# Query projections of a cross-attention stack with the activations stationary: six of eleven, in split fp32r products

## The chip, the cores and the metric

One Trainium2 chip, eight cores, one batch element to each core; no core talks to another. The metric is the device time of the slowest core, in microseconds.

## The reference, cut to what matters

Four blocks follow each other on x (112 rows of 512). L0 and L3 are latent attention blocks, L1 holds two cross-attentions (L1a, L1b) with 16 heads of 128 and a learned bias key and value each, L2 is a cross-attention with 16 heads of 32; each of L0, L1, L2 and L3 ends in an MLP of width 2048. What the change touches is the query of L1:

```python
def _cross_attention(q_in, kv_in, wq, bq, wk, bk, wv, bv, wo, bo, bias_k, bias_v):
    qh = (q_in @ wq + bq).reshape(b, q_len, H, K)
    kh = (kv_in @ wk + bk).reshape(b, t, H, K)
    vh = (kv_in @ wv + bv).reshape(b, t, H, K)
    ...
    logits = jnp.einsum('bqhk,bthk->bhqt', qh, kh) / scale
    weights = jax.nn.softmax(logits, axis=-1)
    ctx = jnp.einsum('bhqt,bthk->bqhk', weights, vh).reshape(b, q_len, H * K)
    return ctx @ wo + bo
```

with q_in the layer norm of x (h below), 112x512, and wq 512x2048.

## The kernel before, in words

**Groups, chunks, units.** Work is cut into eleven head groups g of 512 output columns: g = 0 is L0, 1 to 4 are L1a, 5 to 8 are L1b, 9 is L2, 10 is L3. A group has four chunks c of 128 columns; in L1 a chunk is one head. A weight unit is 128x2048 fp32 (1 MB): `("q", g)`, `("k", g)`, `("v", g)`, `("o", g)`, and `w1`, `w2` of the MLPs. Units live in 12 slots of SBUF (`raw`; `wsp` is the same memory as fp32r).

**Split products.** Keys, values, outputs and the second MLP matrix are computed from high and low parts: `mm3` (L552 to L556) issues high x high, high x low and low x high as three fp32r matmuls. The parts are made by a `split` item in two halves: ScalarE writes the rounded high part into a second slot (L742), VectorE subtracts it and leaves the low part in the unit's own slot (L883). Queries and the first MLP matrix are plain fp32 products: `query` (L590 to L604) takes the weights straight from `raw` as the stationary side, 128x128 at a time, with hT (h transposed, 128 x 4 x 112) moving. The chunks land transposed, two in bank T_B and two in bank Q_B; ScalarE moves each to `q_raw` with bias and scale (`query`, L783 to L791), and VectorE makes a high and a low part of each (`queries`, L937 to L943).

**One order for all engines.** `make_plan` writes a single list, PLAN. Each engine walks it and executes its own part of each item, in order, so an item that waits holds up everything that follows it on that engine. SP walks the list of units in the order of their first use and loads each as soon as the slot that `place_units` gave it is free. POOL issues small DMAs.

**A group of L1** is written by `head_attention(g, ...)`. For each chunk c: the scores of c + 1; `turn` of c (three transposes of the normalised rows into T_B, one eviction by ScalarE); exponentials and `norm` of c + 1; the keys of chunk c of group g + 1; `out` of c - 1; `pv` and `attended` of c; then weight halves, and behind chunk 2 the query of group g + 1, behind chunk 3 its first scores. The values of group g + 1 are put behind chunks 0, 1 and 3 (for g = 1, where they run one ahead, behind 0 and 1). Six queries are issued this way: g + 1 = 2, 3, 4 and 6, 7, 8. Those of 1 and 5 are issued in `boundary`, behind the layer norm, those of 0, 9 and 10 elsewhere.

**Banks.** The users of T_B are listed in `T_USERS` in plan order (`query` and `turn`); each waits until the user ahead of it has been evicted (`bank_free` with `tq_free`). A query of four chunks releases T_B after its first two evictions. `Q_USERS` does the same for Q_B; in L1 no `turn` uses Q_B.

**The clock.** `warm` items issue products of the identity matrix at the layer norms.

Of the kernel before, what the change touches and what calls it, by code (L numbers as in the profile page):

```python
# [28 lines left out]
P = 128  # L29
KC = D // P  # L30
LP = LC + 1
LX = LP + LQ
GC = 4
GF = GC * P
WT = KC * GF
MU = 2048 // GF
# [54 lines left out]
def make_plan():  # L91
# [13 lines left out]
    def put(*items):  # L105
        plan.extend(items)

    def both(unit):
        return [("split", unit, piece) for piece in (0, 1)]

    def split(unit, pieces=(0, 1)):
        put(*[("split", unit, i) for i in pieces])
# [22 lines left out]
    def head_attention(g, unit_ahead, between=(), keys_ahead=0, values_ahead=0):  # L135

        more = g + 1 in OF[g].groups
        for c in range(GC):
            if c < GC - 1:
                put(("scores", g, c + 1))  # L140
            put(("turn", g, c))
            if c < GC - 1:
                put(("exps", g, c + 1), ("norm", g, c + 1))
            if c == 0 and g - 1 in OF[g].groups:
                split(("v", g + 1), (1,))
            if c == GC - 1 and unit_ahead:
                split(unit_ahead, (1,))
            if c + keys_ahead < GC and ("keys", g + 1, c) not in between:
                put(("keys", g + 1, c + keys_ahead))
            if c > 0:  # L150
                put(("out", g, c - 1))
            put(("pv", g, c), ("attended", g, c))
            if c < 2:
                split(("o", g), (c,))
            if c == 2 and unit_ahead:
                split(unit_ahead, (0,))
            if more:
                if c == 2:
                    put(("query", g + 1), ("other queries", g + 1))
                if c == 3:  # L160
                    put(("scores", g + 1, 0), ("exps", g + 1, 0), ("norm", g + 1, 0))
                    split(("v", g + 2), (0,))
                if c + (c == 2) + values_ahead < 3 or (c == 3 and values_ahead == 0):
                    put(("values", g + 1, min(c, 2) + values_ahead))
            elif c == 3 and OF.get(g + 2) and OF[g + 2].kind == "bias":
                split(("v", g + 2))
        put(*between, ("out", g, GC - 1))
# [36 lines left out]
                       [v_1[0], ("keys", 1, 1)], [v_1[1], ("keys", 1, 2)], [("keys", 1, 3)], [("values", 1, 0)]], [("values", 1, 1)])  # L204
    boundary(0, [("values", 1, 2)])
    mlp(0, [("k", 2)])
    boundary(1, [("keys", 2, 0)], [*both(("v", 2)), ("query", 1), *first_scores(1), ("values", 2, 0)])

    head_attention(1, ("k", 3), (), 1, 1)
    for g in (2, 3):  # L210
        head_attention(g, ("k", g + 2))
    head_attention(4, ("k", 6), [("values", 5, 0)])
    boundary(2, [("values", 5, 1)], [("query", 5), *first_scores(5), ("values", 5, 2)])
    for g in (5, 6, 7):
        head_attention(g, ("k", g + 2))
    head_attention(8, None, [("keys", 9, 3)])
# [126 lines left out]
    elif _item[0] == "fc1":  # L343
        S_USERS.append(_item)
WARM = {("start", 0): 12, ("norm", 7): 12, **{("norm", i): 4 for i in (0, 1, 2, 3, 4)}, **{("h", i): 3 for i in range(8)}}
T_USERS = [i for i in PLAN if i[0] in ("query", "turn")]
Q_USERS = [i for i in PLAN if i[0] == "query" or (i[0] == "turn" and len(i) == 4)]
TURNED, _n = {}, 0
for _item in PLAN:
# [12 lines left out]
def program(nc, ctx_d, xt_d, x_d, w_d, vec_d, rows_d, value_rows_d, mask_int_d, mask_bool_d, out_d):  # L362
    with ExitStack() as st:
# [3 lines left out]
        def sem(name):  # L367
# [8 lines left out]
        V = sb("V", [P, 2, 4, GF])  # L376
        Q = sb("Q", [P, 2, GC * LQ], F32R)
        O = sb("O", [P, 2, 2, LQ], F32R)
        turned = sb("turned", [P, 4, 4 * LQ])
        hidden = sb("hidden", [P, 2, 4 * GC, LQ], F32R)  # L380
        prob = sb("prob", [P, 8, LX])
        flat = prob[:].rearrange("p h t -> p (h t)")
# [5 lines left out]
        z = flat[:, q_at + 4 * LQ + D:q_at + 4 * LQ + 2 * D]  # L388
        value_rows = flat[:, 4 * LX + 440:4 * LX + 440 + 2 * GF].rearrange("p (a f) -> p a f", a=2)
        x = sb("x", [P, D])  # L390
        xb = sb("xb", [P, D])
        brow = sb("brow", [P, 2, D])
        hT = sb("hT", [P, KC, LQ])
# [25 lines left out]
        w_split, k_split, q_hi, q_split, s_low, s_rden, s_prob, o_split, x_split = (  # L419
            sem(n) for n in ("weights_split", "keys_split", "query_hi", "query_split", "lowest", "reciprocals",  # L420
                             "probs", "attended_split", "x_split"))
        variance, powered = sem("variance"), sem("reciprocal_deviation")
        added, residual, n_stat, normed, h_dve, g_hi, g_split, prepared, mask_clear, masks = (
            sem(n) for n in ("added", "residual_prepared", "norm_step", "normed", "turned_h_high_half", "gelu_hi", "gelu_split",
# [48 lines left out]

        def tq_free(item, half):

            return (q_out, GC * NTH[item] + 2 * (half + 1)) if item[0] == "query" else turn_done(item, half)

        def half_bank(banks, c):
# [72 lines left out]
        def _(pe):  # L551
# [36 lines left out]
                last.then_inc(v_mm, 1)  # L588

            def query(item, g):  # L590
                w = raw_of(("q", g)).rearrange("p (k f) -> p k f", k=KC)
                if g == 0:
                    pe.wait_ge(xt_in, 16)
                bank_free(tq_free, T_USERS, item, 1, 0)
                bank_free(tq_free, Q_USERS, item, 1, 1)
                for c in range(GC):
                    for k in H_ORDER:
                        pe.wait_ge(*in_raw(("q", g), k // 2))
                        if g in QUERY_NORM:
                            h_ready(QUERY_NORM[g], k)  # L600
                        last = pe.matmul(half_bank((T_B, Q_B), c), w[:, k, c * P:(c + 1) * P], hT[:, k, :],  # L601
                                         start=k == H_ORDER[0], stop=k == H_ORDER[-1])
                    if c % 2 == 1:
                        last.then_inc(q_mm, 1)  # L604

            def scores(item, g, c, part=0):
                L, slot = OF[g], CHUNK[g, c] % KRING
# [101 lines left out]
            for item in PLAN:  # L709
                if item[0] == "keys":  # L710
                    keys(item, *item[1:])
                elif item[0] == "values":
                    values(item, *item[1:])
                elif item[0] == "query":
                    query(item, *item[1:])
                elif item[0] == "scores":
                    scores(item, *item[1:])
                elif item[0] == "turn":
                    turn(item, *item[1:])
                elif item[0] == "pv":  # L720
                    pv(item, *item[1:])
                elif item[0] == "out":
                    out(item, *item[1:])
                elif item[0] == "warm":
                    warm(item, *item[1:])
                elif item[0] == "turn_h":
                    turn_h(item, *item[1:])
                elif item[0] == "fc1":
                    fc1(item, *item[1:])
                elif item[0] == "fc2":  # L730
                    fc2(item, *item[1:])
# [3 lines left out]
        def _(act):  # L735
# [47 lines left out]
            def query(item, g):  # L783
                L = OF[g]
                if NTH[item] == 0:
                    act.wait_ge(prepared, 1)
                for c in range(GC):
                    act.wait_ge(q_mm, 2 * NTH[item] + c // 2 + 1)
                    at = COL[L.name + ".bq"] + 4 * L.groups.index(g) + c
                    part = slice(c * LQ, (c + 1) * LQ)  # L790
                    hi_of(q_raw[:, part], half_bank((T_B, Q_B), c), bias=vec[:, at:at + 1], scale=-L.scale).then_inc(q_out, 1)  # L791

            def exps(item, g, c, part=0):

# [58 lines left out]
            for item in PLAN:  # L853
                if item[0] == "split":
                    split(item, *item[1:])
                elif item[0] == "x_split":
                    x_split_hi(item, *item[1:])
                elif item[0] == "keys":
                    if first:
                        act.wait_ge(vec_in, 16)  # L860
                        first = False
                    keys(item, *item[1:])
                elif item[0] == "values":
                    values(item, *item[1:])
                elif item[0] == "query":
                    query(item, *item[1:])
                elif item[0] == "exps":
                    exps(item, *item[1:])
                elif item[0] == "turn":
                    turn(item, *item[1:])  # L870
                elif item[0] == "attended":
                    attended(item, *item[1:])
                elif item[0] == "turn_h":
                    turn_h(item, *item[1:])
                elif item[0] == "fc1":
                    fc1(item, *item[1:])
# [3 lines left out]
        def _(dve):  # L880
# [44 lines left out]
            def keys(item, g, c):  # L925
# [4 lines left out]
                if L.kind == "bias":  # L930
# [2 lines left out]
                at = COL[L.name + ".bk"] + col  # L933
                lo_of(K[:, slot, LO, 0:w], KV_B[KV_USERS.index(item) % 2][:, 0:w], K[:, slot, HI, 0:w],
                      bias=vec[:, at:at + 1]).then_inc(k_split, 1)

            def queries(item, g, chunks):  # L937
                for c in chunks:
# [109 lines left out]
            for item in PLAN:  # L1048
# [9 lines left out]
                    x_split_lo(item, *item[1:])  # L1058
                elif item[0] == "keys":
                    keys(item, *item[1:])  # L1060
                elif item[0] == "query":
                    queries(item, item[1], [0])
                elif item[0] == "other queries":
                    queries(item, item[1], [1, 2, 3])
                elif item[0] == "scores":
                    scores(item, *item[1:])
                elif item[0] == "norm":
# [92 lines left out]
```

## Time and profile before

| | us |
|---|---|
| median of the runs shown (3) | 548.19 |
| lowest and highest | 530.47, 549.85 |
| the profiled execution, its own time | 531.6 |
| its span on the slowest core (core 3) | 529.6 |
| spans of the eight cores | 526.95 to 529.6 |
| TensorE, VectorE, ScalarE busy in the span | 499.7, 310.3, 293.9 |

All times in views are microseconds from the start of the span of core 3. PE is TensorE (PEld its weight loads, which overlap), DVE is VectorE, ACT is ScalarE, SPq the DMA queue of SyncE. An engine is busy while an instruction of it is in its records; matmuls overlap each other, so two that follow each other at 0.23 us may last 0.39 each. PEclk is the granted clock as a share of 2.4 GHz. One fp32 matmul of 128x112 leaves two records.

### The profile page before, as it was taken

What the parts mean: (1) busy time and instruction counts of PE and PEld (TensorE: products, weight loads), DVE (VectorE), ACT (ScalarE), POOL (GpSimd) and SP (SyncE); (2) the same over time, 40 slices, a digit from 0 to 9 for tenths busy, and PEclk for the clock granted to TensorE, in tenths of its full rate; (3) what the DMA queues carried; (4) which work ended last, traced back from release to release, by engine and by line L of the source; (5) the groups of instructions that cost most, each with busy time, mean ns of one, the idle gap of its engine ahead of it and who ended that gap; (6) DMA issues with size and microseconds to landing.
All of it is one profiled execution on the core that took longest, in us unless ns stands there. A gap on an engine that the chain in (4) does not pass through costs nothing.

```text
span 529.6 us, 9084 instructions; the slowest of 8 cores (527.0 to 529.6 us)
## 1 busy us (share of the span) xinstructions
PE 499.7 (94%) x3360; PEld 429.5 (81%) x3360; DVE 310.3 (59%) x684; ACT 293.9 (56%) x640; POOL 17.2 (3%) x38
## 2 busy tenths in 40 slices
PE   3999999999989999999999999999998998899897
PEld 3767788889879899889989899888766887666795
DVE  3386734665565756755565657556575375458372
ACT  3357835554555656735565656464486464348371
POOL 2000000010000000010000000000000100000000
PEclk8899999999999999999999999999999999879999
DMA  8997247990610908481371809489970199710000
GB/s 204 284 295 245 83 160 252 267 283 29 192 48 18 280 22 243 122 240 52 89 229 39 267 15 269 161 242 266 302 226 2 51 252 296 231 50 32 2 1 19
DMA packets 24394, 84.21 MB, mean 159 GB/s; under 512 B 3040, under 2 KB 3824, under 8 KB 24352
## 3 DMA queue, kind: packets, MB, share of 16 engines
q1 hardware_dynamic: 22848, 80.70, 50.7%
q0 software_dynamic: 1216, 2.55, 2.4%
q8 instruction: 29, 0.48, 0.4%
q10 hardware_dynamic: 288, 0.37, 0.3%
q14 instruction: 13, 0.11, 0.1%
HBM read 83.37 MB, written 0.23 MB: 158 GB/s over the span
## 4 chain that ended last, share of the span: by engine, by line
PE 68%; issue 17%; ACT 6%; DVE 5%; DMA 3%; SPq 1%; POOL 0%; POOLq 0%
PE bank L554 14%; PE bank L556 13%; PE bank L555 13%; PE bank L683 8%; PE bank L601 6%; PE bank L617 5%; PE bank L629 3%; PE bank L642 3%; DMA raw<-weights 3%; DVE wsp L883 3%; ACT wsp L742 2%; ACT prob L801 1%; PE bank L650 1%; ACT L738 1%; SPq L506 1%
## 5 line engine op out<-in xcount | busy, mean ns | idle before, releaser
L883 DVE TENSOR_TENSOR wsp<-raw,wsp 128x1024 fp32r<-128x1024 f32 (+1 forms) x100 | 118.1, 1202 | 40.4 <-ACT wsp L742 40.2
L742 ACT ACTIVATE wsp<-raw 128x1024 fp32r<-128x1024 f32 (+1 forms) x100 | 101.2, 1040 | 15.2 <-PE bank L556 12.7
L554 PE MATMUL bank<-ctx,wsp 128*128 128x376 f32 (+1 forms) x176 | 65.1, 370 | 6.4 <-DVE wsp L883 6.4
L556 PE MATMUL bank<-ctx,wsp 128*128 128x376 f32 (+1 forms) x176 | 61.3, 348 | 0.0
L555 PE MATMUL bank<-ctx,wsp 128*128 128x376 f32 (+1 forms) x176 | 61.3, 348 | 0.0
L683 PEld LDWEIGHTS bank<-hT,raw 128*128 128x128 f32 x512 | 58.8, 192 | 2.5 <-issue 1.6
L683 PE MATMUL bank<-hT,raw 128*128 128x112 f32 x512 | 59.1, 275 | 1.2 <-ACT hT L743 1.2
L554 PE MATMUL bank<-wsp,ctx 128*128 128x512 f32 (+3 forms) x140 | 58.5, 418 | 0.8 <-DVE wsp L883 0.8
L556 PE MATMUL bank<-wsp,ctx 128*128 128x512 f32 (+3 forms) x140 | 56.2, 401 | 0.0
L555 PE MATMUL bank<-wsp,ctx 128*128 128x512 f32 (+3 forms) x140 | 56.0, 400 | 0.0
L742 ACT ACTIVATE V<-bank 128x512 f32<-128x512 f32 (+3 forms) x35 | 20.9, 598 | 59.8 <-PE bank L556 59.8
L617 PE MATMUL bank<-K,Q 32*112 32x488 f32 (+2 forms) x240 | 46.8, 380 | 4.0 <-issue 2.4
L601 PE MATMUL bank<-hT,raw 128*128 128x112 f32 x352 | 41.4, 275 | 1.5 <-DMA raw<-weights 1.1
L554 PEld LDWEIGHTS bank<-ctx,wsp 128*128 128x128 f32 x176 | 33.7, 191 | 10.5 <-issue 9.3
L601 PEld LDWEIGHTS bank<-hT,raw 128*128 128x128 f32 x352 | 40.3, 192 | 2.1 <-DMA raw<-weights 1.3
L629 PE MATMUL bank<-ident,prob 112*128 112x112 f32 (+3 forms) x272 | 36.6, 264 | 3.7 <-DVE prob L968 2.8
L617 PEld LDWEIGHTS bank<-K,Q 32*112 32x112 f32 (+1 forms) x240 | 27.9, 173 | 14.0 <-issue 6.1
L629 PEld LDWEIGHTS bank<-ident,prob 112*128 112x128 f32 (+3 forms) x272 | 29.8, 143 | 10.1 <-issue 5.5
L884 DVE SCALAR_TENSOR_TENSOR K<-bank,vec,K 128x375 fp32r<-128x375 f32 (+2 forms) x44 | 27.5, 624 | 15.5 <-ACT K L743 15.5
L801 ACT ACTIVATE prob<-prob,low 112x488 f32<-112x488 f32 (+1 forms) x48 | 31.8, 671 | 6.9 <-DVE low L956 6.9
L556 PEld LDWEIGHTS bank<-ctx,wsp 128*128 128x128 f32 x176 | 33.8, 192 | 1.2
L555 PEld LDWEIGHTS bank<-ctx,wsp 128*128 128x128 f32 x176 | 33.9, 193 | 0.9
(96 smaller groups left out, 753.9 us busy)
## 6 DMA issues: line engine op xcount, KB each, us to landing
raw<-weights SPq DMA_DIRECT2D x150, 512.0 KB, 7.7
brow<-bias_rows POOLq DMA_DIRECT2D x9, 224.0 KB, 7.6
raw<-weights SPq DMA_DIRECT2D x4, 256.0 KB, 10.7
raw<-ctx_t SPq DMA_DIRECT2D x2, 375.0 KB, 6.0
hT<-x_t ACTq DMA_DIRECT2D x1, 224.0 KB, 3.3
x<-x_rows POOLq DMA_DIRECT2D x1, 224.0 KB, 10.5
out<-x SPq DMA_DIRECT2D x1, 224.0 KB, 2.4
mask_i<-mask_int POOLq DMA_DIRECT2D x1, 164.1 KB, 10.6
```

The lines of the kernel that those rows point to most:

```text
L554: pe.matmul(out, lhs(HI), rhs(HI), start=start, stop=False)
L555: pe.matmul(out, lhs(HI), rhs(LO), start=False, stop=False)
L556: return pe.matmul(out, lhs(LO), rhs(HI), start=False, stop=stop)
L601: last = pe.matmul(half_bank((T_B, Q_B), c), w[:, k, c * P:(c + 1) * P], hT[:, k, :], start=k == H_ORDER[0], stop=k == H_ORDER[-1])
L617: last = pe.matmul(S_B[S_USERS.index(user) % 2][0:LQ, 0:L.cols], Q[r, a, c * LQ:(c + 1) * LQ], K[r, slot, b, 0:L.cols], start=(a, b) == (H ...
L629: last = pe.transpose((T_B, Q_B)[n][0:m, t * LQ:(t + 1) * LQ], prob[0:LQ, score_row(g, SCORE[g, c] + j), t0:t0 + m], ident[0:LQ, 0:LQ])
L642: last = pe.matmul(PV_B[:, 0:LQ], V[0:m, g % 2, t, c * P:(c + 1) * P], PT[0:m, CHUNK[g, c] % 2, t * LQ:(t + 1) * LQ], start=t == 0, stop=t ...
L683: last = pe.matmul(b[:, c * LQ:(c + 1) * LQ], w[:, k, c * P:(c + 1) * P], hT[:, k, :], start=k == H_ORDER[0], stop=k == H_ORDER[-1])
L742: return act.activation(dst, src, ACT.Copy, scale=scale)
L801: act.activation(row, src, ACT.Exp, bias=low[0:LQ, n % 8:n % 8 + 1], scale=-1.0, accum_out=den[0:LQ, n % 8:n % 8 + 1]).then_inc(s_exp, 1)
L883: return dve.tensor_tensor(dst, src, hi.bitcast(F32), ALU.subtract)
L884: return dve.scalar_tensor_tensor(dst, src, bias, hi.bitcast(F32), ALU.add, ALU.subtract)
```

## The change

The six queries are computed with h stationary. `h_parts` makes, once in L1a and once in L1b, a high part (ScalarE) and a low part (VectorE) of hT in `h_split`, which lies on the memory of `turned` (used by L0, L2 and L3 only). The query's weights are split like the others, both halves in chunk 1 of the group ahead. `query` then issues four `mm3`, with `h_split` stationary (128x112) and 512 weight columns moving, into Q_B: rows of queries, 112x512. ScalarE copies them to `q_row` (on the memory of `y`, which L1 does not use). `turn_q`, a new item behind the query (and behind values, where a chunk has both), transposes the four chunks into T_B; ScalarE evicts the four with bias and scale to `q_raw` as before, and VectorE makes the parts. `T_USERS` holds `turn_q` in the place of these queries; its users wait for all four evictions.

```diff
+ROWS = (2, 3, 4, 6, 7, 8)
...
             if c < 2:
                 split(("o", g), (c,))
+            if more and c == 1:
+                split(("q", g + 1))
             if c == 2 and unit_ahead:
                 split(unit_ahead, (0,))
             if more:
                 if c == 2:
-                    put(("query", g + 1), ("other queries", g + 1))
+                    put(("query", g + 1))
...
                 if c + (c == 2) + values_ahead < 3 or (c == 3 and values_ahead == 0):
                     put(("values", g + 1, min(c, 2) + values_ahead))
+                if c == 2:
+                    put(("turn_q", g + 1), ("other queries", g + 1))
...
-    boundary(1, [("keys", 2, 0)], [*both(("v", 2)), ("query", 1), *first_scores(1), ("values", 2, 0)])
+    boundary(1, [("keys", 2, 0)], [*both(("v", 2)), ("query", 1), *first_scores(1), ("values", 2, 0), ("h_parts", 1)])
...
-    boundary(2, [("values", 5, 1)], [("query", 5), *first_scores(5), ("values", 5, 2)])
+    boundary(2, [("values", 5, 1)], [("query", 5), *first_scores(5), ("values", 5, 2), ("h_parts", 2)])
...
-T_USERS = [i for i in PLAN if i[0] in ("query", "turn")]
+T_USERS = [i for i in PLAN if i[0] in ("turn", "turn_q") or (i[0] == "query" and i[1] not in ROWS)]
...
         def tq_free(item, half):
 
+            if item[0] == "turn_q":
+                return q_out, GC * (NTH["query", item[1]] + 1)
+            if item[0] == "query" and item[1] in ROWS:
+                return q_rows, ROWS.index(item[1]) + 1
...
             def query(item, g):
+                if g in ROWS:
+                    w = [split_of(("q", g), s).rearrange("p (k f) -> p k f", k=KC) for s in (HI, LO)]
+                    bank_free(tq_free, Q_USERS, item, 1, 1)
+                    pe.wait_ge(h_parts, 2 * (1 + g // 5))
+                    for k in range(KC):
+                        pe.wait_ge(*split_done(("q", g), k // 2))
+                        last = mm3(Q_B[0:LQ, :], lambda s: h_split[:, s, k, :], lambda s: w[s][:, k, :], k == 0, k == KC - 1)
+                    last.then_inc(q_mm, 2)
+                    return
...
+            def turn_q(item, g):
+                bank_free(tq_free, T_USERS, item, 1, 0)
+                pe.wait_ge(q_rows, ROWS.index(g) + 1)
+                for c in range(GC):
+                    last = pe.transpose(T_B[:, c * LQ:(c + 1) * LQ], q_row[0:LQ, c * P:(c + 1) * P], ident[0:LQ, 0:LQ])
+                last.then_inc(q_turned, 1)
...
+                if g in ROWS:
+                    act.wait_ge(q_mm, 2 * NTH[item] + 2)
+                    hi_of(q_row[0:LQ, :], Q_B[0:LQ, :]).then_inc(q_rows, 1)
+                    return
...
+            def turn_q(item, g):
+                L = OF[g]
+                act.wait_ge(q_turned, ROWS.index(g) + 1)
+                for c in range(GC):
+                    at = COL[L.name + ".bq"] + 4 * L.groups.index(g) + c
+                    part = slice(c * LQ, (c + 1) * LQ)
+                    hi_of(q_raw[:, part], T_B[:, part], bias=vec[:, at:at + 1], scale=-L.scale).then_inc(q_out, 1)
+
+            def h_parts_hi(item, i):
+                act.wait_ge(h_act, 2 * i + 2)
+                act.wait_ge(h_dve, 2 * i + 2)
+                if i == 2:
+                    act.wait_ge(q_mm, 2 * (NTH["query", 4] + 1))
+                hi_of(h_split[:, HI, :, :], hT[:]).then_inc(h_parts_act, 1)
...
+            def h_parts_lo(item, i):
+                dve.wait_ge(h_parts_act, 1 if i == 1 else 2)
+                lo_of(h_split[:, LO, :, :], hT[:], h_split[:, HI, :, :]).then_inc(h_parts, 2)
```

## Rows read from the trace of the kernel before

**Rows 1.** The page: busy time of each engine; granted clock in 40 slices.
```profile
PE 499.7 (94%) x3360; PEld 429.5 (81%) x3360; DVE 310.3 (59%) x684; ACT 293.9 (56%) x640; POOL 17.2 (3%) x38
...
PEclk8899999999999999999999999999999999879999
```

**Rows 2.** Windows; columns: us, busy PE, PEld, DVE, ACT, POOL, clock, DMA, GB/s.
```profile
284.60:313.40 28.80, 28.80 (x178) 26.35 (x177) 17.21 (x39) 16.78 (x37) 0.48 (x1) 1.00 0.49 147
...
143.30:154.00 10.70, 8.94 (x51) 7.09 (x51) 7.35 (x17) 7.52 (x16) 0.50 (x1) 1.00 0.40 105
```

**Rows 3.** Waits of TensorE, 139 to 345 us; columns: us in total, times, longest.
```profile
PE bank L554 <- DVE O L884: 1.4, 2, 1.1
PE bank L629 <- DVE prob L968: 1.0, 3, 0.4
```

**Rows 4.** The chain that ended last, around the query of group 4.
```profile
195.49 3.57 PE bank L601 x32
199.06 0.29 PE bank L629 x3
```

**Rows 5.** The chain: first of a dozen `values` products, and the scores behind.
```profile
181.45 0.25 PE bank L554
...
184.24 0.51 PE bank L617 x3
```

**Rows 6.** Last `values` product and its eviction (timeline); 112x512 evictions (by form).
```profile
183.85 0.39 PE L556 MATMUL bank<-wsp,ctx 128*128 128x512 f32 x1
...
184.28 0.60 ACT L742 ACTIVATE V<-bank 128x512 f32<-128x512 f32 x1 [1.49 <-PE bank L556]
...
L742 ACT ACTIVATE V<-bank 112x512 f32<-112x512 f32 x2 | 1.2, 600 | 6.0 <-PE bank L556 6.0
```

**Rows 7.** Timeline: transposes, and one set that VectorE released.
```profile
148.32 0.42 DVE L968 TENSOR_SCALAR prob<-prob,rden 112x376 f32<-112x376 f32 x1
...
148.88 0.48 PE L629 MATMUL bank<-ident,prob 112*128 112x112 f32 x3 [0.36 <-DVE prob L968]
...
178.26 0.45 PE L629 MATMUL bank<-ident,prob 112*128 112x112 f32 x3
...
230.02 0.55 PE L671 MATMUL bank<-ident,prob 112*128 112x112 f32 x4
```

**Rows 8.** Evictions of query chunks: two in the timeline; all, by form.
```profile
170.22 0.60 ACT L743 ACTIVATE prob<-bank,vec 128x112 f32<-128x112 f32 x2 [1.19 <-PE bank L601]
...
L743 ACT ACTIVATE prob<-bank,vec 128x112 f32<-128x112 f32 x44 | 13.2, 351 | 23.6 <-PE bank L601 23.6
```

**Rows 9.** Timeline of VectorE and ScalarE, chunks 1 and 2 of group 3.
```profile
189.84 1.23 DVE L883 TENSOR_TENSOR wsp<-raw,wsp 128x1024 fp32r<-128x1024 f32 x1 [0.61 <-ACT wsp L742]
191.81 0.55 DVE L953 TENSOR_REDUCE low<-bank 112x1 f32<-112x376 f32 x1 [0.75 <-PE bank L617]
...
192.45 0.57 ACT L801 ACTIVATE prob<-bank,low 112x376 f32<-112x376 f32 x1
...
193.34 0.42 DVE L968 TENSOR_SCALAR prob<-prob,rden 112x376 f32<-112x376 f32 x1
...
195.78 1.05 ACT L742 ACTIVATE wsp<-raw 128x1024 fp32r<-128x1024 f32 x1
```

**Rows 10.** Timeline of TensorE, and windows, where the clock is below full.
```profile
445.35 0.57 PE L671 MATMUL bank<-ident,x 112*128 112x112 f32 x4 [1.51 <-DVE x L991]
...
454.41 0.92 PE L617 MATMUL bank<-K,Q 32*112 32x488 f32 x6 [1.56 <-issue]
...
457.39 0.61 PE L555 MATMUL bank<-ctx,wsp 128*128 128x488 f32 x1
...
462.80 0.38 PE L555 MATMUL bank<-ctx,wsp 128*128 128x488 f32 x1
...
456.30:459.70 3.40, 3.40 (x11) 2.33 (x11) 0.29 (x2) 1.26 (x5) 0.00 (x0) 0.51 0.96 245
...
466.60:473.40 6.80, 6.80 (x20) 4.49 (x19) 2.91 (x9) 0.82 (x3) 0.00 (x0) 0.50 0.01 2
```

**Rows 11.** Loads: SP's issues from 170 us; issues of 139 to 345 us.
```profile
170.21 29.68 SPq L506 DMA_DIRECT2D raw<-weights  x10
...
raw<-weights SPq DMA_DIRECT2D x55, 512.0 KB, 6.6
```

**Rows 12.** By form: high and low part of hT, as L0 and L3 make them.
```profile
L742 ACT ACTIVATE ctx<-hT 128x448 fp32r<-128x448 f32 x2 | 1.1, 568 | 0.3 <-DVE hT L1027 0.3
...
L883 DVE TENSOR_TENSOR ctx<-hT,ctx 128x448 fp32r<-128x448 f32 x2 | 1.2, 622 | 0.7 <-ACT ctx L742 0.7
```

More of the change, by code:

```diff
@@ L378, in program @@
         O = sb("O", [P, 2, 2, LQ], F32R)
+        turned_at = -(-nc.sbuf_base // 32) * 32
         turned = sb("turned", [P, 4, 4 * LQ])
+        assert nc.sbuf_base == turned_at + 4 * 4 * 4 * LQ
+        h_split = nc.alloc_sbuf_tensor_at("h_split", [P, 2, KC, LQ], F32R, offset=turned_at)
         hidden = sb("hidden", [P, 2, 4 * GC, LQ], F32R)
@@ L390, in program @@
         x = sb("x", [P, D])
+        q_row = y
         xb = sb("xb", [P, D])
@@ L421, in program @@
                              "probs", "attended_split", "x_split"))
+        q_rows, q_turned, h_parts_act, h_parts = sem("query_rows"), sem("query_turned"), sem("h_high_part"), sem("h_parts")
         variance, powered = sem("variance"), sem("reciprocal_deviation")
@@ L715, in _ @@
                     query(item, *item[1:])
+                elif item[0] == "turn_q":
+                    turn_q(item, *item[1:])
                 elif item[0] == "scores":
@@ L866, in _ @@
                     query(item, *item[1:])
+                elif item[0] == "turn_q":
+                    turn_q(item, *item[1:])
+                elif item[0] == "h_parts":
+                    h_parts_hi(item, *item[1:])
                 elif item[0] == "exps":
@@ L1060, in _ @@
                     keys(item, *item[1:])
-                elif item[0] == "query":
+                elif item[0] == "h_parts":
+                    h_parts_lo(item, *item[1:])
+                elif item[0] == "query" and item[1] not in ROWS:
                     queries(item, item[1], [0])
                 elif item[0] == "other queries":
-                    queries(item, item[1], [1, 2, 3])
+                    queries(item, item[1], [0, 1, 2, 3] if item[1] in ROWS else [1, 2, 3])
                 elif item[0] == "scores":
```

## The prediction

> **What bounds the kernel now.** I read the busy table and the clock line first [rows 1]: TensorE is busy 94% of the span, VectorE 59%, ScalarE 56%, and the clock is at full speed but for four slices. Then the stage that the change touches, by windows [rows 2]: one whole head group of L1 (from one query to the next, 28.8 us) has TensorE busy for all of its 28.80 us, at granted clock 1.00. The table of waits over all of L1 [rows 3] gives TensorE two wait kinds of 1.4 and 1.0 us in 206 us, the longest 1.1; most of them lie where the window of 143.3 to 154 us shows 8.94 us busy of 10.7. So in L1 time is the sum of what TensorE executes, and each pause of TensorE that is added is added to the time. Last I read the chain around a query [rows 4]: 32 records from 195.49 to 199.06, that is 3.57 us, and the three transposes of the next `turn` follow at once.
>
> **The change, part by part** (six turnovers: groups 1 to 2, 2 to 3, 3 to 4, 5 to 6, 6 to 7, 7 to 8).
>
> *The query's products.* Gone: 3.57 us of fp32 matmuls [rows 4]. New: four times three fp32r matmuls, 512 columns moving. `values` issues just such a dozen: from 181.45 to the next item at 184.24, 2.79 us [rows 5]; the stationary side has 112 columns in place of 128, which in `out` has the same spacing, so I take 2.79. Four transposes of 112x128 come on top. Four transposes of this shape in `turn_h` last 0.55 us from first start to last end, three in `turn` 0.45 [rows 7], so one more costs 0.10, and four cost 0.40 of issue. Saved per turnover: 3.57 - 2.79 - 0.40 = 0.38 us.
> For the moving side the Trainium skill (TensorE: Matmul & The Clock Gate, "Back-to-back issue gap") has N / 2.4 + 2.5 ns for an isolated warm matmul, 216 ns at 512 columns; the trace's 2.79 / 12 is 0.233, and the measurement decides. By the page the dozen would be 2.59 and all six turnovers together 1.2 us cheaper than in my sum.
>
> *The first wait.* `turn_q` stands right behind `query` in TensorE's order: for five of six turnovers `values` has no item in chunk 2, and for the first none either, its tiles being one chunk ahead. So the transposes wait until ScalarE has copied the whole 112x512 row block. A 512-column matmul ends 0.39 after its start, 0.16 later than the next could start; ScalarE begins 0.04 after the end (184.24 to 184.28); the copy of 112x512 takes 0.60 [rows 6]; and TensorE restarts 0.14 after its releaser (148.32 + 0.42 to 148.88) [rows 7]. Sum 0.16 + 0.04 + 0.60 + 0.14 = 0.94 us in which TensorE does nothing. ScalarE is free then: its last work ahead is a weight half of 1.05 us that starts at 195.78 [rows 9], 0.3 us into the query of 195.49.
>
> *The second wait.* Next in TensorE's order is `turn(g, 3)`, which writes the same bank T_B as the transposes, and now waits for all four evictions of them (before, its bank was released by the query's first half, long done). Last transpose's drain 0.16, ScalarE 0.04 later, four evictions of 128x112: two take 0.60 and one alone 0.35, so each further one 0.25, four 0.35 + 3 x 0.25 = 1.10 [rows 8]; then 0.14 to restart. Sum 1.44 us. Behind `turn(g, 3)` wait keys, out, pv and the next scores, which is all that TensorE has; nothing can step in. Bounds for the two together: 1.70 if the handovers between engines cost nothing, 3.06 if they cost twice what the rows show; I take 2.38, as each of them has a row of its own.
>
> *The split of query weights.* Two more halves per group, 1.05 us of ScalarE and 1.23 of VectorE each [rows 9], in chunk 1. Both engines are in order, so the minimum of the following scores (at 191.81 in group 3) is queued behind the subtraction of 189.84 and two more: 189.84 + 3 x 1.2 = 193.4, 1.6 us later. Its exponential (192.45) and normalisation (ending 193.76) move as much. The `turn` that reads them starts at 199.06 [rows 4], 5.3 us behind. So I cost it at 0; TensorE's work in chunk 2, query included, hides it. Without that cover it would be 1.6 us a turnover, 9.6 in all.
>
> *Loads.* The query's unit must now be there one chunk (a quarter of 28.8, some 7 us) earlier, and takes a second slot between its split and its product. The load of the weights that the query at 195.49 reads was issued at 170.21, and one takes 6.6 us to land [rows 11]; 18 us are left, more than the 7, so 0. SP's order of units changes by one place, with the same bytes. POOL's queue is not passed.
>
> *The parts of h*, once in L1a and L1b: 0.57 us of ScalarE and 0.62 of VectorE [rows 12] behind the first group's scores and values, a chunk's length or more ahead of any user. I take 0; both bare on the path would be 2.4.
>
> *VectorE's casts.* The same eight per group, later. Four evictions 0.25 apart outrun them; the next scores come after keys, out and pv of chunk 3, so 0.
>
> Sum so far: 6 x (0.94 + 1.44 - 0.38) = 6 x 2.00 = 12.0 us.
>
> *The clock.* Each turnover leaves TensorE some 3 us in which it runs seven transposes and stands still for 2.4. What such a stretch does to the clock is seen once in this trace, in L3: a pause of 1.56 us ended by the scores at 454.41; soon after, the granted clock is 0.51 for 3.4 us (the 1.2 GHz level), and matmuls of 488 columns last 0.61 us instead of 0.38 [rows 10]. It fell once more at 466.6, for 6.8 us, behind small scores and transposes with a pause of 0.64. In the other direction, L1's longest pause, 1.1 us, lies in the window of 143.3 to 154 and left the clock at 1.00 [rows 2, 3], and so did the 1.51 us ahead of `turn_h` at 445.35, behind which warm-up products stand [rows 10]. A fall of 3.4 us at half speed, with products queued, costs 1.7 us. From both sides: no fall, 0; a fall in every turnover, 10.2. The added stretch is emptier than any of these, but it lies between dense products on both sides; the slowest of eight cores sets the time, so what counts is the core with most falls. I take the middle, three falls of six: 5.1 us.
> [...]
>
> **Sum.** The profiled execution took 531.6 us (span 529.6). It is near the fastest of the three runs shown (530.47); their median, 548.19, is 3% above it, and the sum is not made against that. 531.6 + 12.0 + 5.1 = 548.7 us, 3.2% slower.
>
> **The rivals.**
> - *No fall of the clock* (0.22). For it: the pauses of 1.1 and 1.51 us that left the clock alone [rows 3, 10]. Against: a turnover holds 2.4 us of pause, the one that lowered it 1.56. 531.6 + 12.0 = 543.6.
> - *A fall in every turnover* (0.13). For it: 2.4 us of pause against 1.56. 531.6 + 12.0 + 10.2 = 553.8.
> - *Waits behind the added splits* (0.08). The halves of chunk 1 on VectorE delay minimum and normalisation until `turn(g, 3)` waits; it decides once the delay of 1.6 us exceeds the 5.3 us of slack [rows 4, 9], say where the split also waits for its slot. 548.7 + 9.6 = 558.3.
> - *Not slower: the second wait isn't there* (0.05). If `turn(g, 3)` were released before the evictions end, the 1.44 goes, and what is left per turnover is 0.94 - 0.38 = 0.56, with a pause too short to lower the clock: 531.6 + 3.4 = 535.0, within 2%. It decides as soon as a turnover's net cost is under 1.77 us. Were the first wait hidden too, 6 x 0.38 is gained: 529.3. Against it: the list of T_B's users holds `turn_q` directly ahead of `turn(g, 3)`, and its release counts all four evictions.
> - That the change does nothing (the matmuls staying fp32) is excluded by the code: both operands become fp32r tiles.
>
> **How the numbers follow.** The forecast (some falls, one to five) has 0.52, and by itself runs from 545.3 to 552.1. The range goes from just under the case without falls, with handovers a little cheaper, to the case of six: 542.0 to 555.0. About 2% is what a measurement of this kernel can tell from no change; that is 10.6 us, so slower needs more than 542.2. Cases at or above 543.6 hold 0.95, of which the lowest may come out a little under the bound: slower 0.88, same 0.11, faster 0.01.
>
> **What would show it.** Right: twelve fp32r records of the query in about 2.8 us; a first pause of about 0.9 us ended by ScalarE's row copy and a second of about 1.4 us ended by its evictions, six times each, and no other new wait of TensorE; some stretches of 3.4 us at granted clock 0.5 right behind them. Wrong: `turn(g, 3)` following `turn_q` at once, TensorE waiting for normalised rows or split weights, or a clock of 1.00 through all of L1, which would take 5 us off.

## The result, and the profile after

The changed kernel is slower: 1.0219 times the kernel before on the same chip, 95% interval 1.0178 to 1.026, which is 11.6 us on 531. The profiled execution took 542.94 us, with a span of 540.9 on the slowest core, against 531.6 and 529.6. The medians over all runs, 553.0 and 540.98, also hold executions in which one die ran at a lower granted clock; the ratio leaves those out. The interval leaves open whether it is more than 2% slower, but not that it is slower. The forecast was 548.7 in a range of 542.0 to 555.0: the sign and the range held, and the time fell nearest to the rival at 543.6, whose condition, no fall of the clock, was not met.

The page of the kernel after, for [rows 1]: the busy time of the engines, and the granted clock in 40 slices.

```profile
PE 500.1 (92%) x3264; PEld 424.2 (78%) x3264; DVE 324.2 (60%) x698; ACT 308.5 (57%) x660; POOL 17.2 (3%) x38
...
PEclk8799999999899999999999999999999999899999
```

TensorE is busy for the same 500 us in a span that is 11 us longer, so on balance the added time is time in which it stands still. The table of waits over L1 says where (139 to 360 us; us in total, times, longest), for [rows 3]:

```profile
PE bank L659 <- ACT prob L775: 7.1, 6, 1.2
...
PE bank L633 <- ACT prob L774: 4.7, 6, 0.8
...
PE bank L659 <- DVE prob L1027: 1.0, 3, 0.4
```

Two kinds are new, six times each: `turn(g, 3)` (L659) waiting for the evictions of the query's chunks (L775), and `turn_q` (L633) waiting for the copy of its rows (L774). The third stood there before. The chain around the query of group 7, for [rows 4]:

```profile
294.85 0.23 PE bank L568
...
297.41 0.24 PE bank L570
...
297.67 0.61 ACT prob L774
298.28 0.14 issue
298.42 0.59 PE bank L633 x4
299.03 1.10 ACT prob L775 x4
...
300.17 0.51 PE bank L659 x3
300.68 0.19 PE bank L568
```

The chain leaves TensorE twice: 0.61 us for the row copy, 1.10 for the four evictions. From the query's first piece to the first keys product it is 5.83 us, where the chain before has 3.86 (195.49 to 199.35, [rows 4]): 1.97 more. The timeline of the same kernel (start, us, engine) shows one turnover whose clock fell (query at 262.23) and two without (294.62, 325.47):

```profile
262.23 0.46 PE L568 MATMUL bank<-wsp,h_split 128*112 128x512 f32 x1
...
267.79 0.51 PE L659 MATMUL bank<-ident,prob 112*128 112x112 f32 x3 [1.19 <-ACT prob L775]
268.06 0.42 PE L568 MATMUL bank<-ctx,wsp 128*128 128x376 f32 x1
...
271.68 0.47 PE L568 MATMUL bank<-wsp,O 128*112 128x512 f32 x1
...
294.62 0.46 PE L568 MATMUL bank<-wsp,h_split 128*112 128x512 f32 x1
...
297.25 0.39 PE L570 MATMUL bank<-wsp,h_split 128*112 128x512 f32 x1
...
297.67 0.60 ACT L774 ACTIVATE prob<-bank 112x512 f32<-112x512 f32 x1 [1.48 <-PE bank L570]
...
298.42 0.57 PE L633 MATMUL bank<-ident,prob 112*128 112x112 f32 x4 [0.78 <-ACT prob L774]
...
300.17 0.51 PE L659 MATMUL bank<-ident,prob 112*128 112x112 f32 x3 [1.18 <-ACT prob L775]
...
325.47 0.46 PE L568 MATMUL bank<-wsp,h_split 128*112 128x512 f32 x1
...
331.29 0.42 PE L568 MATMUL bank<-ctx,wsp 128*128 128x376 f32 x1
...
333.44 0.40 PE L568 MATMUL bank<-wsp,O 128*112 128x512 f32 x1
```

The kernel before, same view:

```profile
284.39 1.84 PE L601 MATMUL bank<-hT,raw 128*128 128x112 f32 x15
...
313.25 1.95 PE L601 MATMUL bank<-hT,raw 128*128 128x112 f32 x16
```

From one query to the next is the best measure of a turnover: 28.86 us before, 30.85 after without a fall (1.99 more here, 1.95 in the median of all cores), 32.39 after with one, so this fall costs 1.54. The five turnovers behind the first are alike, and are called steady below. In the fallen one the dozen keys products take 3.62 us (268.06 to 271.68), in the other 2.15 (331.29 to 333.44). The windows (us, busy PE, PEld, DVE, ACT, POOL, clock, DMA, GB/s) show both falls of this core, behind the first and the fourth turnover:

```profile
145.50:148.90 3.40, 3.20 (x13) 2.87 (x14) 2.09 (x7) 1.54 (x3) 0.00 (x0) 0.50 0.97 390
268.40:271.80 3.40, 3.40 (x13) 3.39 (x12) 1.67 (x4) 1.33 (x2) 0.00 (x0) 0.50 0.98 264
```

Read core by core, the granted clock of each trace gives the number of stretches of 3.4 us at half clock, one of 6.8 counted as two. The table holds all of the profiled executions, those of the experiments too. Every core also starts the program with 6.8 or 10.2 us at half clock, and some end in such a stretch; these are left out.

| kernel | L1, eight cores | L2 | L3 | all | on the slowest core |
|---|---|---|---|---|---|
| before | 0 | 0 | 13 | 13 | 3 |
| after | 11 | 0 | 8 | 19 | 3 |
| e1_bank | 2 | 4 | 11 | 17 | 5 |
| e2_ahead | 11 | 5 | 11 | 27 | 3 |
| e3_no_low | 11 | 0 | 8 | 19 | 3 |
| e4_warm | 0 | 5 | 9 | 14 | 2 |
| e5_k_first | 0 | 6 | 10 | 16 | 4 |
| e6_ahead_no_low | 9 | 5 | 10 | 24 | 3 |

The change adds eleven falls in L1, one or two to a core, and the cores have five fewer in L3. On the core that sets the time the count is the same, three: before, core 3 had all of them in L3 ([rows 10] show them); after, core 1 has two in L1 and one in L3.

Without falls the six turnovers add up as follows. The first takes 28.42 us on core 4, which has no fall there, against 26.67 before: 1.75 more. Each steady one takes 1.95 more, and nothing is added between groups 4 and 5, where the query did not change. 1.75 + 5 x 1.95 = 11.5, and the spans of the slowest cores differ by 11.3.

That the two agree hides a balance of falls. On core 1 the fall behind the first turnover costs 0.67 us (29.09 against 28.42; TensorE has waits there in the kernel before too, [rows 2]), the one behind the fourth 1.54, together 2.2. From the last query of L1 to the end it takes 215.5 us, core 3 of the kernel before 216.4; without the 1.95 of the last turnover that is 2.8 us less, with one fall in L3 in place of three.

### The profile page after: what moved, and what is told of

It reads as the page before. It is cut to its first block, busy times and chain, and to the rows that moved or that the text cites. A ratio compares the mean times of both kernels' runs of the same rounds, so it can differ in the third digit from the quotient of the medians.

```text
span 540.9 us, 8942 instructions; the slowest of 8 cores (538.3 to 540.9 us)
## 1 busy us (share of the span) xinstructions
PE 500.1 (92%) x3264; PEld 424.2 (78%) x3264; DVE 324.2 (60%) x698; ACT 308.5 (57%) x660; POOL 17.2 (3%) x38
## 4 chain that ended last, share of the span: by engine, by line
PE 69%; issue 16%; ACT 7%; DVE 5%; DMA 2%; POOL 0%; SPq 0%; POOLq 0%
PE bank L568 16%; PE bank L570 15%; PE bank L569 15%; PE bank L713 8%; PE bank L647 5%; PE bank L659 4%; PE bank L672 3%; DVE wsp L938 2%; PE bank L624 2%; DMA raw<-weights 2%; ACT wsp L774 2%; ACT prob L775 1%; ACT prob L852 1%; PE bank L680 1%; ACT L770 1%
## 5 line engine op out<-in xcount | busy, mean ns | idle before, releaser
L938 DVE TENSOR_TENSOR wsp<-raw,wsp 128x1024 fp32r<-128x1024 f32 (+1 forms) x112 | 131.7, 1204 | 41.2 <-ACT wsp L774 40.9
L774 ACT ACTIVATE wsp<-raw 128x1024 fp32r<-128x1024 f32 (+1 forms) x112 | 112.7, 1043 | 13.6 <-PE bank L570 12.6
L568 PE MATMUL bank<-ctx,wsp 128*128 128x376 f32 (+1 forms) x176 | 66.2, 376 | 7.3 <-DVE wsp L938 7.3
L570 PE MATMUL bank<-ctx,wsp 128*128 128x376 f32 (+1 forms) x176 | 62.5, 355 | 0.0
L569 PE MATMUL bank<-ctx,wsp 128*128 128x376 f32 (+1 forms) x176 | 62.5, 355 | 0.0
L713 PEld LDWEIGHTS bank<-hT,raw 128*128 128x128 f32 x512 | 58.8, 192 | 2.5 <-issue 1.6
L713 PE MATMUL bank<-hT,raw 128*128 128x112 f32 x512 | 59.1, 275 | 1.3 <-ACT hT L775 1.3
L568 PE MATMUL bank<-wsp,ctx 128*128 128x512 f32 (+3 forms) x140 | 57.5, 411 | 0.8 <-DVE wsp L938 0.8
L570 PE MATMUL bank<-wsp,ctx 128*128 128x512 f32 (+3 forms) x140 | 55.2, 394 | 0.0
L569 PE MATMUL bank<-wsp,ctx 128*128 128x512 f32 (+3 forms) x140 | 55.0, 393 | 0.0
L774 ACT ACTIVATE V<-bank 128x512 f32<-128x512 f32 (+3 forms) x35 | 20.9, 596 | 46.9 <-PE bank L570 46.9
L659 PE MATMUL bank<-ident,prob 112*128 112x112 f32 (+3 forms) x272 | 37.0, 266 | 10.9 <-ACT prob L775 7.1
L659 PEld LDWEIGHTS bank<-ident,prob 112*128 112x128 f32 (+3 forms) x272 | 29.3, 142 | 18.4 <-ACT prob L775 8.4
L568 PEld LDWEIGHTS bank<-ctx,wsp 128*128 128x128 f32 x176 | 34.6, 197 | 11.4 <-issue 10.2
L570 PEld LDWEIGHTS bank<-ctx,wsp 128*128 128x128 f32 x176 | 34.6, 197 | 1.4
L569 PEld LDWEIGHTS bank<-ctx,wsp 128*128 128x128 f32 x176 | 34.7, 197 | 1.1
L1027 DVE TENSOR_SCALAR prob<-prob,rden 112x488 f32<-112x488 f32 (+2 forms) x80 | 33.0, 438 | 2.0
L775 ACT ACTIVATE K<-bank,vec 128x375 fp32r<-128x375 f32 (+2 forms) x44 | 25.6, 581 | 14.7 <-PE bank L570 14.6
## 6 DMA issues: line engine op xcount, KB each, us to landing
mask_i<-mask_int POOLq DMA_DIRECT2D x1, 164.1 KB, 10.2
```

The costliest lines, as they stand in the source:

```text
L568: pe.matmul(out, lhs(HI), rhs(HI), start=start, stop=False)
L569: pe.matmul(out, lhs(HI), rhs(LO), start=False, stop=False)
L570: return pe.matmul(out, lhs(LO), rhs(HI), start=False, stop=stop)
L659: last = pe.transpose((T_B, Q_B)[n][0:m, t * LQ:(t + 1) * LQ], prob[0:LQ, score_row(g, SCORE[g, c] + j), t0:t0 + m], ident[0:LQ, 0:LQ])
L713: last = pe.matmul(b[:, c * LQ:(c + 1) * LQ], w[:, k, c * P:(c + 1) * P], hT[:, k, :], start=k == H_ORDER[0], stop=k == H_ORDER[-1])
L774: return act.activation(dst, src, ACT.Copy, scale=scale)
```

## The experiments

Six kernels, five rounds each against the kernel before. W names the theory of the two waits, O that of the order in which engines take their items, S that of the amount of added splits, in the expectations that follow.

**e1_bank: the second wait alone.** The query's transposes go to Q_B, which the row copy has just released, so that `turn(g, 3)` needn't wait for them.

```diff
-T_USERS = [i for i in PLAN if i[0] in ("turn", "turn_q") or (i[0] == "query" and i[1] not in ROWS)]
-Q_USERS = [i for i in PLAN if i[0] == "query" or (i[0] == "turn" and len(i) == 4)]
+T_USERS = [i for i in PLAN if i[0] == "turn" or (i[0] == "query" and i[1] not in ROWS)]
+Q_USERS = [i for i in PLAN if i[0] in ("query", "turn_q") or (i[0] == "turn" and len(i) == 4)]
...
-                bank_free(tq_free, T_USERS, item, 1, 0)
+                bank_free(tq_free, Q_USERS, item, 1, 1)
...
-                    last = pe.transpose(T_B[:, c * LQ:(c + 1) * LQ], q_row[0:LQ, c * P:(c + 1) * P], ident[0:LQ, 0:LQ])
+                    last = pe.transpose(Q_B[:, c * LQ:(c + 1) * LQ], q_row[0:LQ, c * P:(c + 1) * P], ident[0:LQ, 0:LQ])
...
-                    hi_of(q_raw[:, part], T_B[:, part], bias=vec[:, at:at + 1], scale=-L.scale).then_inc(q_out, 1)
+                    hi_of(q_raw[:, part], Q_B[:, part], bias=vec[:, at:at + 1], scale=-L.scale).then_inc(q_out, 1)
```

> The changed kernel, with the four query transposes written into Q_B (free by then) in place of T_B, so that turn(g, 3) no longer waits for their evictions. Theory W (the loss is the two waits of TensorE at each of six turnovers, 0.94 and 1.4 us, less 0.38 of cheaper products, plus one or two falls of the clock): the second wait goes, 6 x 1.4 = 8.3 us, and with a pause of 0.94 us alone no fall is left in L1; 534 to 536 us, ratio 1.005 to 1.010. Theory S (split query weights load ScalarE and VectorE, and cost time themselves): TensorE waits for normalised rows or evictions instead, over 538 us, ratio above 1.012.

Measured: 1.0082, 1.0054 to 1.011. Its waits in L1 (139 to 345 us):

```profile
PE bank L633 <- ACT prob L774: 4.7, 6, 0.8
...
PE bank L659 <- DVE prob L1027: 0.7, 2, 0.3
```

and its queries in the timeline:

```profile
286.66 0.46 PE L568 MATMUL bank<-wsp,h_split 128*112 128x512 f32 x1
...
316.10 0.46 PE L568 MATMUL bank<-wsp,h_split 128*112 128x512 f32 x1
```

The second wait is gone, the first is as it was, and a steady turnover takes 29.44 us: 0.58 more than before, 1.41 less than after. The first turnover gains 0.71 only (27.71 against 28.42, cores without a fall there), so the wait alone gives 0.71 + 5 x 1.41 = 7.8 us; the ratios differ by 7.3. Falls in L1 are two in place of eleven, where none was expected, but that shows in no gain: the slowest core has five in all in place of three.

**e2_ahead: both waits.** On top of e1, the query is put ahead of `out` and `pv` in chunk 2, so that they cover the row copy.

```diff
+            if more and c == 2:
+                put(("query", g + 1))
             if c > 0:
                 put(("out", g, c - 1))
...
             if more:
-                if c == 2:
-                    put(("query", g + 1))
```

> As e1_bank, and the query is put ahead of out(g, 1) and pv(g, 2) in chunk 2, so that 1.35 us of products of TensorE stand between the query and its transposes. Theory W: no wait is left at a turnover, and what remains is 0.38 us saved in each: 6 x 0.38 = 2.3 us faster than before, 528.5 to 531 us, ratio 0.993 to 0.999. Theory S: the query now comes 1.35 us sooner behind its split halves and waits for them; ratio 1.003 or more.

Measured: 1.0073, 1.0046 to 1.0099; the expected 0.993 to 0.999 was missed. The timeline of its slowest core:

```profile
140.11 0.39 PE L568 MATMUL bank<-wsp,h_split 128*112 128x512 f32 x1
...
150.28 0.73 PE L568 MATMUL bank<-wsp,O 128*112 128x512 f32 x1 [1.72 <-DVE O L939]
...
168.80 0.39 PE L568 MATMUL bank<-wsp,h_split 128*112 128x512 f32 x1
...
286.93 0.40 PE L568 MATMUL bank<-wsp,h_split 128*112 128x512 f32 x1
...
291.06 0.55 PE L633 MATMUL bank<-ident,prob 112*128 112x112 f32 x4
...
291.45 0.45 PE L659 MATMUL bank<-ident,prob 112*128 112x112 f32 x3
...
291.65 0.33 DVE L939 SCALAR_TENSOR_TENSOR O<-bank,vec,O 128x112 fp32r<-128x112 f32 x1 [2.93 <-ACT O L775]
...
303.88 0.39 PE L570 MATMUL bank<-wsp,ctx 128*128 128x512 f32 x1
...
304.32 0.50 PE L568 MATMUL bank<-wsp,ctx 128*128 128x512 f32 x1
304.65 0.39 PE L569 MATMUL bank<-wsp,ctx 128*128 128x512 f32 x1
...
315.72 0.40 PE L568 MATMUL bank<-wsp,h_split 128*112 128x512 f32 x1
```

Transposes of the query and of `turn(g, 3)` now follow without a wait. But a steady turnover takes 28.79 us, only 0.07 less than before, where the products' saving alone would be 0.38. The missing 0.31 lies at 304.32 to 304.65: that product starts 0.44 behind the one ahead of it and the next 0.33 behind it, in place of 0.23 each. The waits give the releaser, VectorE's weight half (L938):

```profile
PEld bank L568 <- DVE wsp L938: 5.1, 6, 2.0
PE bank L568 <- DVE O L939: 2.2, 3, 1.7
```

The query moved on TensorE, and with it VectorE's work moved: the eviction of `out` now ends 2.93 us of idle time there, and what is queued behind it comes late. The longest of these waits, 2.0 and 1.7 us, are the weight load and the start of one product, at 150.28 in the first turnover, and there the clock fell on all eight cores: L1 has eleven falls again. That turnover takes 28.69 us in place of 26.67, half of the 3.9 us that e2 loses.

**e3_no_low: are the added splits of any weight?** VectorE makes 8 of 1024 columns of each low half of the query's weights, and the second product reads the high part again; the low part of the query's weights is left out of the computation.

```diff
-                        last = mm3(Q_B[0:LQ, :], lambda s: h_split[:, s, k, :], lambda s: w[s][:, k, :], k == 0, k == KC - 1)
+                        last = mm3(Q_B[0:LQ, :], lambda s: h_split[:, s, k, :], lambda s: w[HI][:, k, :], k == 0, k == KC - 1)
...
+                if unit[0] == "q":
+                    half = slice(half.start, half.start + 8)
```

> The changed kernel, but VectorE makes only 8 columns of the low part of each half of the query weights, and the second of the three products of a query reads the high part again: the low part of the query weights is left out of the computation; TensorE issues as many products as in the changed kernel. Theory W: VectorE's 1.2 us a half were hidden; same as the changed kernel within 0.5 us, ratio to before 1.021. Theory S: 12 x 1.2 us less of VectorE shows, up to 7 us less, ratio 1.008 to 1.016.

Measured: 1.0233, 1.0209 to 1.0257, within the interval of the changed kernel, with as many falls. From query to query:

```profile
294.81 0.46 PE L568 MATMUL bank<-wsp,h_split 128*112 128x512 f32 x1
...
325.64 0.46 PE L568 MATMUL bank<-wsp,h_split 128*112 128x512 f32 x1
```

30.83 us against 30.85: in the changed kernel these subtractions of VectorE are covered. ScalarE's halves of the same weights are made in every version here.

**e4_warm: the clock alone.** Five identity products into Q_B behind the query's transposes, that is, in the second wait. Nothing waits less.

```diff
                 last.then_inc(q_turned, 1)
+                warm_up(Q_B, 5)
```

> The changed kernel, with five products of the identity matrix (1.2 us of TensorE) issued into Q_B inside the second wait. Their results are overwritten. If it is the standing still of TensorE at the turnovers that lowers the clock: granted clock 1.00 through all of L1 on every core, waits as long as in the changed kernel when counted from transposes to turn(g, 3), and 1.5 to 3 us less on the cores that had one or two falls: ratio 1.015 to 1.018. If the falls have another cause: stretches of 3.4 us at 0.5 as in the changed kernel, ratio 1.021.

Measured: 1.0218, 1.0191 to 1.0245; the expected 1.015 to 1.018 was missed. Its timeline (core 2) shows the products in the gap:

```profile
296.43 0.57 PE L633 MATMUL bank<-ident,prob 112*128 112x112 f32 x4 [0.78 <-ACT prob L775]
296.84 1.29 PE L575 MATMUL bank<-ident 128*128 128x128 f32 x10
298.18 0.51 PE L660 MATMUL bank<-ident,prob 112*128 112x112 f32 x3
```

and its windows (core 0) what the clock did in L1 and behind it:

```profile
120.00:355.00 235.00, 227.47 (x1312) 200.51 (x1311) 149.31 (x315) 140.41 (x301) 4.22 (x8) 1.00 0.48 132
...
360.00:440.00 80.00, 76.45 (x562) 62.35 (x561) 47.02 (x110) 47.11 (x109) 3.04 (x5) 0.98 0.63 179
```

Through L1 the clock is 1.00 on all eight cores: it is TensorE's standing still in the turnovers that lowers it there. But the time hardly moves. On average over the executions behind the ratios the slowest core takes 541.0 us, in e3, whose falls are those of the changed kernel, 541.7: 0.7 less, which the intervals don't tell from nothing. In the profiled execution five cores fall in L2, where neither the kernel before nor the changed one does, and L3 has nine falls in place of eight. The slowest core still has two, at 540.3 us; the one core without any in L1 to L3 is at 535.7:

```profile
core 2: 540.3 us, clock 0.987
...
core 7: 535.7 us, clock 0.994
```

**e5_k_first: e2's loss, by order.** On top of e2, the first half of the keys' split for two groups on is put ahead of the query, into VectorE's idle time.

```diff
             if more and c == 2:
+                split(unit_ahead, (0,))
                 put(("query", g + 1))
...
-            if c == 2 and unit_ahead:
+            if c == 2 and unit_ahead and not more:
                 split(unit_ahead, (0,))
```

> As e2_ahead, with the first half of the key weights k(g + 2) split ahead of the query in chunk 2 in place of behind pv(g, 2). In e2_ahead no wait is left between query and turn(g, 3), but turn(g + 1, 0) waits some 0.8 us for normalised rows, as VectorE stands still for 2.9 us ahead of the attended rows and then has two weight halves, the casts and the keys in one run. Theory O (the order of items around the query puts VectorE's work too late): with one half moved into its idle stretch the wait goes, 0.38 us are saved in each steady turnover, and the time is 528.5 to 532 us, ratio 0.995 to 1.002. Theory S (the split of query weights is what VectorE has too much of): it stays as e2_ahead, ratio 1.005 to 1.009.

Measured: 0.9985, 0.9964 to 1.0006 (median 530.49 against 531.26). Its queries:

```profile
282.00 0.40 PE L569 MATMUL bank<-wsp,h_split 128*112 128x512 f32 x1
...
310.46 0.40 PE L569 MATMUL bank<-wsp,h_split 128*112 128x512 f32 x1
```

A steady turnover takes 28.46 us, 0.40 less than before: what three products save over fp32 ones, with nothing given back, and no fall in L1. The first takes 26.75 (26.67 before; 28.69 in e2), so the gain is five times 0.40, 2.0 us. In the profiled execution the median core is at 525.3, before at 527.5. On average over the executions behind the ratio it is 525.8 against 526.7, at a mean granted clock of 0.9857 against 0.9880; the difference of the clocks, taken of 526 us, is 1.2 us, an estimate of what falls took back. The ratio shows 0.8, which can't be told from nothing. Six cores fall in L2, core 1 at the window

```profile
384.30:387.70 3.40, 3.40 (x9) 2.14 (x7) 1.94 (x9) 0.78 (x4) 0.00 (x0) 0.50 0.82 257
```

and core 1, with four falls, sets the time, while core 0 has none:

```profile
core 0: 523.8 us, clock 0.990
core 1: 529.3 us, clock 0.976
```

**e6_ahead_no_low: e2's loss, by amount.** e2 with the omission of e3 (the low part of the query's weights is left out): if it is the amount of VectorE's work that is too much, it must mend e2 as e5 does.

```diff
-                        last = mm3(Q_B[0:LQ, :], lambda s: h_split[:, s, k, :], lambda s: w[s][:, k, :], k == 0, k == KC - 1)
+                        last = mm3(Q_B[0:LQ, :], lambda s: h_split[:, s, k, :], lambda s: w[HI][:, k, :], k == 0, k == KC - 1)
...
+                if unit[0] == "q":
+                    half = slice(half.start, half.start + 8)
```

> As e2_ahead, but VectorE makes only 8 columns of the low part of each half of the query weights, and the second of the three products of a query reads the high part again: the low part of the query weights is left out of the computation. Theory O: these two subtractions run in chunk 1, ahead of the stretch in which VectorE stands still; same as e2_ahead, ratio 1.006 to 1.009. Theory S: 2.4 us of VectorE less in each group shows, the waits for normalised rows shrink, ratio 0.995 to 1.002.

Measured: 1.0055, 1.0037 to 1.0073. The queries of its timeline stand at 288.09 and 316.88, 28.79 us apart, as in e2. The ratio lies just under what O gave and outside what S gave: it is the place of VectorE's halves that costs, and leaving out the added ones does not mend it. The waits for normalised rows that the expectation of e5 names are 0.6 us in all of e2's L1; what e5 removed is the wait for the weight half.

## Why the prediction was right, and which term was mis-sized

**Query's products, 0.38 us saved: held.** e5, in which both waits are gone, gains 0.40 a turnover.

**First wait, 0.94: held.** The last product starts at 297.25, the next could have started at 297.48, the transposes start at 298.42: 0.94. e2, which fills it with `out` and `pv`, has no such wait.

**Second wait, 1.44: held.** From 298.42 four transposes occupy some 0.40, and `turn(g, 3)` starts at 300.17: 1.35. e1 removed it alone and a steady turnover lost 1.41. What was left, 0.58, is the 0.56 that the rival without the second wait had worked out.

**Splits, loads, parts of h, casts, all 0: held as forecast.** No wait for split weights was added, e3 takes most of the added subtractions away and gains nothing, e5 keeps all of the split and gives nothing back in a steady turnover, and between groups 4 and 5 the traces differ by nothing although `h_parts` lies there. The cover is the order of this kernel, though: in e2, with the same work in another order, VectorE's halves are late by 0.31 us a steady turnover.

**Sum of the turnovers, 6 x 2.00 = 12.0: measured 11.5.** The first turnover is the cheaper one, 1.75.

**The clock, 5.1: the mis-sized term.** "I take the middle, three falls of six" at 1.7 us each, added to the time of before. Measured are one or two falls to a core, at 1.54 us behind a steady turnover and 0.67 behind the first. On the core that sets the time they cost 2.2 us, and nothing of that is left in the time, as this core has two falls fewer in L3 than the one that set it before, worth 2.8. The prediction had those three falls of L3 before it, in [rows 10], and used them for the price of a fall alone: it took the falls of L1 to come on top and those of L3 to stay. The term should have been a difference: what falls over the whole program cost on the core that sets the time after, less what they cost on the core that sets it before. The same error stands in "a clock of 1.00 through all of L1, which would take 5 us off": e4 made it so, and it took off some 0.7.

So the range held in part by luck: the time is that of the rival without a fall, whose condition was not met, and it is in the range as this reached down to that rival. Of the other rivals, the fall in every turnover and the waits for split weights did not come, and the second wait was there.

The cause of the falls in L1 was rightly named. In the trace TensorE stands still for 0.94 and 1.35 us with four transposes between, the clock is at 0.50 right behind some of these turnovers, and with products in the second gap (e4) it is 1.00. A gap of this length is no sure fall: 11 of 48 turnovers (six on each of eight cores) had one. The Trainium skill (TensorE: Matmul & The Clock Gate, "Why this matters for your kernels") warns of idle gaps between bursts of matmuls that are longer than these, as the clock then drops back; these shorter ones were enough in 11 of 48 cases, and the measurement decides.

By the section "Back-to-back issue gap" of the same page of the Trainium skill, with its formula for an isolated matmul, an estimate for the dozen products is 12 x 0.216 = 2.59 us; measured are 2.86 (294.62 to 297.48), and the measurement decides.

**What is open.** Why one turnover lowers the clock and the next, equal to it in the records, doesn't; and why a kernel that keeps the clock up in L1 falls in L2 or more often in L3 (e1, e4, e5). That they lie elsewhere is shown by the table; what moves them wasn't settled. So it is also open whether the eleven falls of L1 took the place of the five that L3 lost, or fell by chance on other cores.

Of all versions e5 is the best: 2.3% under the changed kernel (1.0219 / 0.9985), and not to be told from the kernel before.

## What to carry to other kernels

A cheaper operation in place of one on the bound engine is worth its saving only if the engine's order has independent work behind every new handover: here 0.38 us saved stood against 2.3 us of waiting in a chain of product, copy, transpose and eviction. A free bank for the transposes and two moves of items in the list removed the waits (28.46 us a turnover against 28.86 before). An item that moves takes the other engines' parts with it, so the same move must be followed through each queue (VectorE's halves in e2, mended in e5). Clock falls are counted over the whole program and on the core that sets the time, before and after, and not added stage by stage.

## What was not expected of the hardware

- From the last query of L1 to the end, a core without any fall is some 3 us shorter than one with two: 213.9 us on core 7 of e4 against 216.8 on core 0; in e5 212.6 on core 0 (none), 215.7 on core 6 (two) and 218.9 on core 1 (four), some 1.5 us to a fall.
- The falls of one kernel can lie in another stage than those of the next. In e4 and e5 L1 is at 1.00 on all cores, and five and six of them fall in L2, where neither the kernel before nor the changed one does.
- Two pauses of 0.78 and 1.18 us (as recorded) with four transposes between lowered the clock for 3.4 us in 11 of 48 turnovers. Eight of these cost some 1.55 us each, the three behind a first turnover 0.64 to 0.69.
